# Four residual blocks in one kernel on 8 cores: chunk order, filler products, four grouped products and later loads

## The edit

Eight edits. Fewer warm-up products ahead of chunk 0 (24 to 17). The core's own x and the constants and weights are loaded once the sixth chunk is scaled, own x behind the weights. ScalarE's and TensorE's order in the first chunks differs. In the last two chunks `row_factors` comes before `layer0`. Seven and eight filler products stand around the batch-norm sum. Five of 14 fillers ahead of the global gate go. The four products with GWH (32 rows each) are issued together, in four banks, instead of one behind each product with WHA.

```diff
-WARM = 24
+WARM = 17
@@ sync
             for ch in range(2, NCH):
                 load_x(ch)
-            sp.dma_start(XOWN[:, :], xown).then_inc(sem("xown_loaded"), 16)
+            sp.wait_ge(sem("a_ready"), NCH - 2)
             sp.dma_start(KC[:, :, :], consts).then_inc(sem("kc_loaded"), 16)
             sp.dma_start(BC[:, :], bcols).then_inc(sem("bc_loaded"), 16)
             sp.dma_start(WT[:, :, :], wmats).then_inc(sem("w_loaded"), 16)
+            sp.dma_start(XOWN[:, :], xown).then_inc(sem("xown_loaded"), 16)
@@ scalar
             deviations(1)
+            squares(3)
             copy_rows(0)
+            mean_squares(2)
             relu(0)
-            mean_squares(2)
-            squares(3)
             deviations(2)
@@ tensor
             row_factors(0)
+            means0(2)
             add_rows(0)
             sums0(3, 0)
-            means0(2)
+            sums0(3, 1)
             layer0(1)
             constants(1)
-            sums0(3, 1)
             row_factors(1)
@@ tensor, chunks 2 to 7
                 constants(ch)
-                layer0(ch)
-                row_factors(ch)
+                if ch < NCH - 2:
+                    layer0(ch)
+                    row_factors(ch)
+                else:
+                    row_factors(ch)
+                    layer0(ch)
@@ tensor, batch norm
+            def keep_clock(bank, times):
+                for _ in range(times):
+                    mm(ps[:, bank, 0:2 * P], ident, WT[:, 0:2, :].rearrange("p a n -> p (a n)"))
+
+            keep_clock(3, 7)
             pe.wait_ge(sem("bnsum_ready"), 1)
             mm(ps[:, 2, 0:2], rowm, small[:, 0:2]).then_inc(sem("bn_mm"), 1)
+            keep_clock(3, 8)
@@ tensor, end
-            stay_busy(1, 14)
+            stay_busy(1, 9)
             pe.wait_ge(sem("lines_summed"), 1)
             stay_busy(1, 3)
@@ modulator
-                mm(ps[:, 4 + n, :], WT[:, WHA, :], columns(ZT[...], n), True, False)
-                pe.wait_ge(sem("gwh_ready"), 1)
-                mm(ps[:, 4 + n, :], GWH[quarter[n], :], columns(GROW[quarter[n], :], n), False, True
-                   ).then_inc(sem("mod_mm"), 1)
+                z = columns(ZT[...], n)
+                last = mm(ps[:, 4 + n, :], WT[:, WHA, :], z, n == 0, n > 0)
+                if n == 0:
+                    pe.wait_ge(sem("gwh_ready"), 1)
+                    for m in range(2 * NS):
+                        last = mm(ps[:, 4 + m, :], GWH[quarter[m], :], columns(GROW[quarter[m], :], m), m > 0, m == 0)
+                last.then_inc(sem("mod_mm"), 1)
```

More of the change, by code:

```diff
@@ L1353, in modulator @@
                 pe.wait_ge(sem("zt_ready"), n + 1)
-                mm(ps[:, 4 + n, :], WT[:, WHA, :], columns(ZT[:, TOK * (n // 2):TOK * (n // 2 + 1)], n), True, False)
-                pe.wait_ge(sem("gwh_ready"), 1)
-                mm(ps[:, 4 + n, :], GWH[quarter[n], :], columns(GROW[quarter[n], :], n), False, True
-                   ).then_inc(sem("mod_mm"), 1)
+                z = columns(ZT[:, TOK * (n // 2):TOK * (n // 2 + 1)], n)
+                last = mm(ps[:, 4 + n, :], WT[:, WHA, :], z, n == 0, n > 0)
[4 more added lines that the diff above has]
+                last.then_inc(sem("mod_mm"), 1)
             def centre(n):
```

## The program it belongs to

```python
x = x + _L0_conv_ref(_gn(x), P1, P3, gamma, beta)   # einsums, relu, batch norm with sums over ALL 32 images
x = x + _L1_conv_ref(_gn(x), emb_W, ..., out_b)     # dense layers with silu, one einsum
x = x + _L2_conv_ref(_gn(x), W, b)                  # 3-tap convolution, row and column sums, relu
x = x + _L3_conv_ref(_gn(x), Wf, ..., bp)           # x is (32, 32, 32, 64), float32

# _L3_conv_ref, its end:
modulator = jnp.einsum('bhwc,cd->bhwd', ctx_all, Wh) + bh   # ctx_all has ctx_global * gate added
x_out = q * modulator
mu = jnp.mean(x_out, axis=-1, keepdims=True)
var = jnp.mean(jnp.square(x_out - mu), axis=-1, keepdims=True)
x_out = (x_out - mu) * jax.lax.rsqrt(var + LN_EPS) * gamma + beta
x_out = jnp.einsum('bhwc,cd->bhwd', x_out, Wp) + bp
```

## Baseline

| | |
|---|---|
| time, median of 3 runs | 248.0 us (247.04 to 248.3) |
| profiled execution, its own time | 248.22 us |
| its span, slowest core (3) | 246.7 us |
| spans of the 8 cores | 241.6 to 246.7 us |
| busy: PE, PEld, DVE, ACT, POOL | 209.2, 130.9, 158.4, 135.0, 27.9 us |
| mean granted TensorE clock, slowest core | 0.960 |
| PE's share of the chain that ended last | 63% |

### Profiler output for the unedited kernel

How to read it: one execution, slowest core, us unless ns; L and a number is a source line. 1 busy time by engine, 2 the same in 40 slices (tenths; PEclk the granted TensorE clock), 3 DMA queues, 4 the chain that set the end, 5 groups by cost and what they waited for, 6 DMA issues and landing times.

```text
span 246.7 us, 6545 instructions; the slowest of 8 cores (241.6 to 246.7 us)
## 1 busy us (share of the span) xinstructions
PE 209.2 (85%) x2620; PEld 130.9 (53%) x2620; DVE 158.4 (64%) x266; ACT 135.0 (55%) x190; POOL 27.9 (11%) x25
## 2 busy tenths in 40 slices
PE   6998798969966329999998879888799989999991
PEld 6874444535544227236533436343399989983330
DVE  2158869994998455573187987856863367975133
ACT  2154579992876665585547410033799996131352
POOL 0000303363000000000000020002700000020033
PEclk9999999997999955899999999999999999999997
DMA  6985405695000000000029940000005950000013
GB/s 177 325 282 178 145 29 174 182 291 194 3 4 0 3 1 0 0 3 5 3 72 335 284 166 0 0 3 0 0 3 166 299 223 3 3 0 0 0 43 128
DMA packets 3772, 22.96 MB, mean 93 GB/s; under 512 B 544, under 2 KB 800, under 8 KB 2080
## 3 DMA queue, kind: packets, MB, share of 16 engines
q1 hardware_dynamic: 3744, 22.56, 28.8%
HBM read 21.51 MB, written 1.05 MB: 91 GB/s over the span
## 4 chain that ended last, share of the span: by engine, by line
PE 63%; ACT 11%; DVE 10%; issue 8%; DMA 5%; POOL 1%; DVEq 0%; ACTq 0%; POOLq 0%; SPq 0%
PE ps L1016 63%; DMA BANDS<-band 5%; ACT WORK L478 2%; ACT R L401 2%; ACT WORK L375 1%; ACT R L473 1%; DVE st L763 1%; POOL gm L341 1%; DVE WORK L789 1%; DVE WORK L923 1%; ACT JUNK L414 1%; ACT XBS L484 1%; DVE PAIRS L615 1%; DVE XBS L853 1%; DVE BANDS L929 1%
## 5 line engine op out<-in xcount | busy, mean ns | idle before, releaser
L1016 PE MATMUL ps<-WORK,WT 64*64 64x512 f32 (+1 forms) x256 | 44.0, 614 | 3.5 <-ACT WORK L478 2.1
L478 ACT ACTIVATE WORK<-ps,BC 128x1024 f32<-128x1024 f32 x24 | 26.1, 1113 | 22.6 <-PE ps L1016 22.6
L1016 PE MATMUL ps<-BANDS 128*64 128x128 f32 x576 | 34.6, 279 | 2.6 <-DVE BANDS L929 1.5
L1016 PEld LDWEIGHTS ps<-BANDS 128*64 128x64 f32 x576 | 33.6, 178 | 4.2 <-issue 4.2
L1016 PEld LDWEIGHTS ps<-WORK,WT 64*64 64x64 f32 (+1 forms) x256 | 13.3, 142 | 24.8 <-issue 24.5
L1016 PE MATMUL ps<-WORK,P 64*64 64x256 f32 x256 | 17.3, 411 | 4.2 <-ACT R L401 4.0
L552 ACT ACTIVATE BANDS<-ps 64x512 f32<-64x512 f32 x32 | 19.2, 599 | 0.3
L633 DVE TENSOR_TENSOR WORK<-WORK,R 128x2048 f32<-128x2048 f32 x8 | 18.3, 2285 | 1.6 <-ACT R L391 1.5
L1016 PE MATMUL ps<-WT,KC 128*128 128x256 f32 x68 | 18.2, 417 | 0.0
L665 DVE TENSOR_REDUCE CSUM<-WORK 128x32 f32<-128x2048 f32 x8 | 18.2, 2277 | 0.0
L1016 PE MATMUL ps<-WORK,SHARE 128*32 128x256 f32 x256 | 16.1, 383 | 0.6 <-ACT WORK L375 0.6
(11 more groups left out here) (151 smaller groups left out, 308.6 us busy)
## 6 DMA issues: line engine op xcount, KB each, us to landing
WORK<-xall SPq DMA_DIRECT2D x7, 1024.0 KB, 7.0
BANDS<-band SPq DMA_DIRECT2D x1, 3072.0 KB, 20.2
BANDS<-band SPq DMA_DIRECT2D x1, 2560.0 KB, 12.6
BANDS<-band SPq DMA_DIRECT2D x1, 2048.0 KB, 9.7
BANDS<-band SPq DMA_DIRECT2D x1, 1536.0 KB, 11.5
WT<-wmats SPq DMA_DIRECT2D x1, 1344.0 KB, 13.6
WORK<-xall SPq DMA_DIRECT2D x2, 512.0 KB, 5.5
XOWN<-xown SPq DMA_DIRECT2D x1, 1024.0 KB, 10.1
```

What stands on the lines that cost most here:

```text
L478: nc.scalar.activation(dst, unit(unit_of(job, s)), ACT.Silu, bias=BC[:, bias:bias + 1]).then_inc(out_of(job, s)[0], 1)
L1016: return nc.tensor.matmul(o, lhsT, rhs, start=start, stop=stop)
```

## Forecast, written ahead of the run

TensorE was taken to bound the places where most of the change acts. Savings of 1.8 + 3.0 + 0.3 + 1.0 + 1.0 + 1.5 + 3.1 = 11.7 us gave 236.3 us, range 233.2 to 240.5.

## On the chip

The edit saved 2.8% of the run time.

The changed kernel takes 240.74 us, median of 4 runs (240.6 to 241.04), against 247.88 us (247.04 to 248.3): ratio 0.9724, 95% interval 0.9697 to 0.9751, or 7.1 us faster. The forecast was 236.3 us with a range to 240.5, so the gain was smaller than forecast and the time lies just above the range.

The account below looks back on a forecast made before the run.

Parts of the forecast that it names:

- the start: Warm-up before chunk 0: 24 products end at 10.7 us, chunk 0's squares at 9.0; seven fewer save about 1.8 us.
- Row factors first: Row factors ahead of the layer fill TensorE's wait for relu; of twice 0.82 us about 1.0 comes back.
- the new order of the first chunks: First chunks: it moves waits about and gives little, 0.3 us, since ScalarE's list stays full.
- The standstill: Fifth chunk: TensorE idle 1.88 us, then half clock; later loads give back 4.1 us, counted as 3.
- the mechanism that was named: Fifth chunk: TensorE's instructions come late behind the queued own x and weights, while the 16 DMA engines are full.
- Batch norm: Clock at 0.50 until about 100 us; fillers should hold it, but other engines bound most, so about 1.0 us.
- Fewer fillers at the end: Gate product waits for 17 fillers 1.5 us beyond its data; five fewer recover 1.5 us.
- The GWH products: End: four in series take 1.05 us each; together they should take about 1.1 us, saving 3.1.
- The forecast's own doubt: Chunks 5 to 7: late loads stall TensorE at half clock, weights and own x arrive late; ends at 249 us.

## Looking back

### Why the forecast of 236.3 us missed 240.74 us

The measured 7.1 us have two main causes. First, TensorE no longer stands still for 1.88 us in the fifth chunk, with half clock behind it: 4.1 us on the slowest core. Second, the four GWH products run at the same time: putting them back one by one costs 2.9 us. Against them stands one part of the change that made the kernel slower: row factors ahead of the layer in the last two chunks cost 2.3 us, since with the layer first and all else changed the kernel took 238.43 us. That step is the largest part of the miss, and without it the time would lie inside the range; the start, which gave 0.3 us of 2.1, is the next.

- **Row factors first, forecast 1.0 us saved: the failing step.** The forecast said that they fill TensorE's wait for relu. They need VectorE's sums, and in the seventh chunk TensorE waited 2.61 us for these, until 67.76 us, where the layer could have begun at about 66.6, behind relu's last record. The trace of the kernel before held this (the lines below): there the sums of that chunk are done at 71.65 us and relu at 70.96, so the new order had to wait for VectorE. The forecast checked ScalarE's list and not VectorE's.

VectorE and ScalarE of the kernel before, seventh chunk:

```profile
71.44 0.21 DVE L674 SCALAR_TENSOR_TENSOR SUMA<-MEANS,CSUM 128x32 f32<-128x32 f32 x1 [0.24 <-DVE CSUM L665]
```

```profile
70.77 0.19 ACT L401 ACTIVATION_READ_ACCUMULATOR R<-ps 128x1 f32 x1
```

- **The clock behind that wait, not in the forecast.** By itself the new order was no loss: the wait of 2.61 us stands where 1.72 us for relu and 0.82 us for the copied rows stood before, and the one core whose clock stayed at 1.00 took 6.98 us for the seventh chunk, from one `add_rows` to the next, and 6.05 us for the eighth, against 6.79 for each before. It gained 0.55 us. On the other seven cores the clock fell to half behind the wait. On the slowest core the layer took 3.16 us instead of 1.96 and the two chunks 14.63 us, 1.05 more than before; another core took 9.1 us for the seventh alone. Against the kernel with the layer first, the slowest core is 1.05 us later at the end of the chunks; another 1.15 us of the 2.3 lie in the blocks behind, and their cause is open.
- **The start, forecast 1.8 + 0.3 us: 0.34 us.** The seven products less end 1.9 us earlier, but chunk 0 had not come: TensorE waited 0.81 us for the DMA, and its second product 0.26 us for VectorE's squares. The forecast had chunk 0's squares done at 9.0 us. That is one core's trace, and among the earliest: in the kernel before, these squares begin at 7.77 to 9.57 us on the eight cores. After, chunk 0 came at 9.6 us on the slowest core. The first chunk's first product was 1.04 us ahead and the third chunk's last only 0.34, so the new order of the first chunks shows no gain; no run has it alone.
- **The standstill, forecast 3 us: 4.1 us, by the mechanism that was named, but with the wrong part of the credit.** With the late loads no core stood still in the fifth or sixth chunk, and putting the loads back brought a standstill of 1.2 us on four cores. That the idle time is a wait for instructions is inferred: no engine is waited for, an instruction transfer lies near it on each core, and with seven products fewer ahead of it its place moves by 13 records, or six to seven products. But two edits take it away, and their gains overlap. The late loads alone, in the kernel before, gave 2.3 us (245.83 against 248.08). Seven warm-up products fewer alone gave 3.7 us (244.41): the idle time is then 1.17 to 1.74 us on half of the cores, and the clock is not halved behind it. The forecast had counted these products for the start alone. On top of all other edits but the row-factor order the late loads are worth 1.7 us (240.11 to 238.43). The Trainium skill, "Runtime: NRT & Kernel Launch", section "Instruction fetch mechanics", says that each sequencer streams its program in blocks through a DMA queue of its own, and that the cost of a block is mostly hidden. The instruction transfers of 0.02 MB in the trace fit the first; the second does not hold here, if the idle time is rightly read, where the data queue kept the DMA engines full and TensorE stood idle for up to 2.15 us.
- **Batch norm, forecast 1.0 us: 0.3 to 0.6 us in the trace, nothing in the time.** The stretch to the first group-norm product is 0.3 us shorter than before, and the first dense product gains 0.3 more. Without the fillers the kernel took 239.93 us, not slower than with them. They held the clock until about 92 us; on the slowest core it then fell all the same and was at 0.50 at 94 to 96 us.
- **Fewer fillers at the end, forecast 1.5 us: 1.2 us.** The gate product then waited 0.66 us for its data.
- **The GWH products, forecast 3.1 us: 3.3 us in the trace, 2.9 us in the time.** Four products with 32 rows each took 1.14 us together, where a single one took 1.12. The Trainium skill, "TensorEngine Tiling (Array Packing)", section "Key Properties", says that different tiles can execute in parallel; by that rule, the trace agrees, with 1.14 us for four.
- **Not forecast: 0.8 us given back** between the first dense product (4.00 us ahead) and the end of the convolutions (3.24 ahead). Groups of products took longer there (1.49 and 1.57 us for 64 records that take 1.12 elsewhere), and from 132 to 138 us the granted clock was 0.81. The stretch took 113.3 to 115.6 us on the eight cores, so a part may lie in which core ends last; the cause was not tested.

The forecast's own doubt, that the late loads would stall the sixth and seventh chunk, holds in part: with the late loads alone in the kernel before, two cores stood 0.17 and 0.65 us in the seventh chunk, and on four more its layer took 0.2 to 0.7 us longer at full clock. With seven warm-up products fewer as well, and the layer first, neither was there on any core.

### What to carry to other kernels

Before an operation is moved ahead of another to fill a wait, look up on the producing engine's timeline when its input is ready: here it was ready 0.7 us later than that of the operation it was moved ahead of, and the move cost 2.3 us. Ask also whether two short waits become one long one, as the clock may fall behind it. An idle time of TensorE with no engine to wait for, beside a full DMA share and an instruction transfer, asks for two remedies, fewer queued bytes there or fewer instructions ahead; each alone takes part of it, and their gains don't add up.

### What the runs showed of the hardware

- TensorE stood idle for 0.17 to 2.15 us with no engine to wait for, while the data queue held the 16 DMA engines at about full share (104% in the window of the slowest core), although the instruction transfer near it is one block of 0.02 MB. Seven products fewer ahead of it moved the place by 13 records, six or seven products, on each core that stood still in the fifth chunk.
- Idle time alone does not tell whether the clock falls. Behind 1.33 and 1.88 us it was halved in the kernel before; behind 1.74 us it stayed at 1.00 with fewer warm-up products; behind the same 2.61 us it was halved on seven cores and not on the eighth. What decides it stays open.
- Filler products kept the clock at 1.00 at 84 to 92 us, where it was 0.50 without them, and the kernel was no faster for it (240.74 us with, 239.93 without).
